# Cross-attention and feed-forward: output weights loaded later, batch 1's Q and K projected ahead of the first scores, a bias product on 32 columns

**Profile.** How to read it: one execution, slowest core, us unless ns; L and a number is a source line. 1 busy time by engine, 2 the same in 40 slices (tenths; PEclk the granted TensorE clock), 3 DMA queues, 4 the chain that set the end, 5 groups by cost and what they waited for, 6 DMA issues and landing times. The chain is left out here.

```text
span 420.1 us, 9125 instructions
## 1 busy us (share of the span) xinstructions
PE 406.5 (97%) x3612; PEld 317.8 (76%) x3612; DVE 259.5 (62%) x518; ACT 169.7 (40%) x374; POOL 56.8 (14%) x97
## 2 busy tenths in 40 slices
PE   8899999999999999998989999999999999999996
PEld 8786667777777777776767777788878888888875
DVE  3764778889899898879897567654422224122212
ACT  3532256656546465655765652442311111111110
POOL 2404212123122122212221000000000000000000
PEclk9999999999999999999999999999999999999999
DMA  9977785756767764777532352552200005000002
GB/s 227 370 230 252 238 272 176 232 180 205 251 203 221 241 215 109 243 243 240 156 105 86 97 172 79 152 175 56 91 11 0 2 0 200 2 0 0 2 0 100
DMA packets 61922, 61.25 MB, mean 146 GB/s; under 512 B 6600, under 2 KB 49608, under 8 KB 59816
## 3 DMA queue, kind: packets, MB, share of 16 engines
q1 hardware_dynamic: 58872, 60.11, 45.7%
q0 software_dynamic: 2048, 0.54, 0.6%
q10 hardware_dynamic: 960, 0.02, 0.1%
HBM read 41.11 MB, written 19.92 MB: 145 GB/s over the span
## 5 line engine op out<-in xcount | busy, mean ns | idle before, releaser
L622 ACT ACTIVATE PT<-PS 128x512 f32<-128x512 f32 x128 | 69.6, 595 | 69.4 <-PE PS L994 67.4
L789 DVE TENSOR_REDUCE mx<-PS 128x4 f32<-128x512 f32 x128 | 82.2, 684 | 16.4 <-PE PS L985 16.0
L579 POOL DMA_DIRECT2D Qst<-nmT x64 | 36.8, 579 | 147.4 <-ACT nmT L588 147.1
L985 PEld LDWEIGHTS PS<-Kst,Qst 24*128 24x128 f32 x512 | 33.3, 185 | 24.9 <-issue 18.8
L766 DVE SCALAR_TENSOR_TENSOR cin<-xin,PS 128x512 f32<-128x512 f32 (+1 forms) x22 | 15.1, 687 | 59.3 <-ACT xin L608 59.3
L985 PE MATMUL PS<-Kst,Qst 24*128 24x128 f32 x512 | 42.3, 283 | 1.7 <-DVE mx L789 1.0
L994 PE MATMUL PS<-Qst,Kst 26*128 26x128 f32 x512 | 42.3, 283 | 0.0
L608 ACT ACTIVATE xin<-PS 128x512 f32<-128x512 f32 (+1 forms) x22 | 13.1, 597 | 66.1 <-PE PS L917 64.0
L1017 PE MATMUL PS<-PT,Vpad 128*32 128x128 f32 x1024 | 37.9, 277 | 0.4 <-ACT reg L629 0.4
L917 PE MATMUL PS<-x2H,gH 128*128 128x512 f32 (+1 forms) x88 | 35.1, 399 | 1.5 <-DVE kq L774 1.1
L917 PE MATMUL PS<-x2H,uH 128*128 128x512 f32 (+1 forms) x88 | 34.9, 396 | 0.0
(11 more groups left out here) (125 smaller groups left out, 782.2 us busy)
## 6 DMA issues: line engine op xcount, KB each, us to landing
stack_scratch<-kqH SPq DMA_DIRECT2D x32, 256.0 KB, 2.9
Kst<-stack_scratch SPq DMA_DIRECT2D x8, 1024.0 KB, 5.2
Qst<-stack_scratch SPq DMA_DIRECT2D x8, 1024.0 KB, 5.2
stack_scratch<-kqL SPq DMA_DIRECT2D x16, 256.0 KB, 3.2
fin<-in_WgT_dram SPq DMA_DIRECT2D x10, 256.0 KB, 3.6
fin<-in_WuT_dram SPq DMA_DIRECT2D x10, 256.0 KB, 3.9
fin<-in_WdT_dram SPq DMA_DIRECT2D x10, 256.0 KB, 3.6
cin<-in_ctxT_dram SPq DMA_DIRECT2D x8, 256.0 KB, 5.1
```

The costliest lines, as they stand in the source:

```text
L579: pool.dma_start(Qst[slot(j[1])][RROWS + p:P:SLOT, u, :, :].bitcast(F32), nmT[q % 2][4 * M * p:4 * M * (p + 1), :].bitcast(F32)).then_inc( ...
L622: act.activation(PT[e % PTN][:, k, :, :], PS[:, 2 + k, :].rearrange("p (c t) -> p c t", c=4), ACT.Exp, scale=DK ** -0.5).then_inc(exp_read ...
L789: dve.tensor_reduce(mx[:, 2 * i + k, :], PS[:, k, :].rearrange("p (m t) -> p m t", m=M), AX.X, ALU.max, negate=True).then_inc(max_ready, 1)
L985: last = pe.matmul(PS[:, h, m * S:m * S + S], Q[SLOT * q:SLOT * q + RROWS, u, m, :], K[SLOT * q:SLOT * q + RROWS, u, m, :], start=True, st ...
```

**Starting point.**

| | before |
|---|---|
| median of 3 runs | 421.79 us (421.15 to 422.35) |
| the profiled execution | 421.92 us, its span 420.1 us |
| PE busy | 406.5 us (97%) |
| DVE busy | 259.5 us (62%) |
| ACT busy | 169.7 us (40%) |
| POOL busy | 56.8 us (14%) |
| granted TensorE clock | 1.0 |
| a load of Qst, 1 MB, issue to landing | 5.2 us (median of 8) |

**Task.**

```python
def proj(x, W, bias):
    y = x @ W.T + bias
    y = y.reshape(b, s, H, dk, M)
    return jnp.transpose(y, (0, 2, 1, 3, 4))
...
qh, kh, vh = (interfere(qh), interfere(kh), interfere(vh))   # x + 0.1*amp*einsum(x, interference)
scores = jnp.einsum('bhqdm,bhkdm->bhqkm', qh, kh) / math.sqrt(dk)
weights = jax.nn.softmax(scores, axis=3)
out = jnp.einsum('bhqkm,bhkdm->bhqdm', weights, vh)
out = jnp.transpose(out, (0, 2, 1, 3, 4)).reshape(b, s, dm)
return out @ Wo.T + bo
...
x = x + _L0_xattn_ref(_layernorm(x, axis=-1), ctx_4096, ctx_4096, ...)
x = x + _L0_ffn_ref(_layernorm(x, axis=-1), L0_ffn_W_gate, L0_ffn_W_up, L0_ffn_W_down)
```

**Modification.** The load of the output weights (1 MB) and of the output bias leaves the start of the DMA queue and goes behind Q's first stack load, on a tile of its own place in memory. Their high part is made in step 3 and their low part in four pieces in steps 5, 7, 9 and 11. Batch 1's K and Q projections and K's transposes go ahead of step 0, V's projection of batch 0 from step 2 to steps 0 and 1. A projection of batch 0 waits for each block of its weights instead of the last. The bias product goes from step -1 to step 9 and is made in 16 matmuls of 32 columns at four column positions, each 128 wide, instead of 4 of 128 columns, 512 wide; its result goes through HBM to be spread over the partitions again. PSUM banks before step 0 go to the least recently used.

```diff
-SECOND = dict(stack_k=0, load_k=2, half_q=0, proj_q=1, stack_q=2, load_q=4, half_v=5, proj_v=6)
+SECOND = dict(stack_q=1, load_k=2, load_q=4, half_v=5, proj_v=6)
...
                 ("xT", 0), ("vpad",), ("xin", 0), *W(QW)[:1], ("stack", KW, 0), ("stack_load", KW, 0), *W(QW)[1:],
-                ("split_ctx", 1), ("norm", 1), ("proj", QW, 0), *W(VW)[:1], ("stack", QW, 0), ("stack_load", QW, 0)):
+                ("split_ctx", 1), ("proj", QW, 0), *W(VW)[:1], ("stack", QW, 0), ("stack_load", QW, 0), ("norm", 1)):
         place(-2, *job)
-    for job in (("xn", 1), *W(VW)[1:2], ("bias", VW), *W(VW)[2:3], ("xT", 1), ("xin", 1), *W(VW)[3:], ("cin", 1),
-                ("biasT",), ("proj", KW, 1), ("Wo",), ("bias_dot",)):
+    for job in (*W(VW)[1:2], ("xn", 1), ("bias", VW), *W(VW)[2:], ("xT", 1), ("xin", 1), ("cin", 1), ("Wo_load",), ("spare", 1),
+                ("proj", KW, 1), ("half", QW, 1), ("biasT",), ("stack", KW, 1), ("proj", QW, 1)):
         place(-1, *job)
-    place(1, "bias_out")
-    place(2, "proj", VW, 0)
+    place(0, "half", VW, 0)
+    place(1, "proj", VW, 0)
+    place(3, "Wo")
+    for k, g in enumerate((5, 7, 9, 11)):
+        place(g, "wo_low", k)
+    place(9, "bias_dot")
+    place(10, "bias_out")
+    place(11, "bias_row")
+    place(13, "bias_load")
...
-        if n < alone:
-            BANK[j] = n % 8
-        elif j[0] == "bias_dot":
-            BANK[j] = 3
-        elif n < before:
-            BANK[j] = 2 + n % 6
-        elif j[0] in ("proj", "out", "gate", "up"):
+        if n < before:
+            free = range(0 if n < alone else 2, 8)
+            BANK[j] = min(free, key=lambda k: max((i for i in range(n) if BANK[banked[i]] == k), default=k - 8))
+        elif j[0] in ("proj", "out", "gate", "up", "bias_dot"):
             BANK[j] = 5
...
-            sp.dma_start(Wn[3][:, :, :], columns(WoT)).then_inc(w_in[3], 16)
-            sp.dma_start(bob[:, :], bo).then_inc(bo_in, 16)
...
+                    if j[0] == "Wo_load":
+                        sp.dma_start(Wn[3][:, :, :], columns(WoT)).then_inc(w_in[3], 16)
+                        sp.dma_start(boq[:, :], bo).then_inc(bo_in, 16)
+                    if j[0] == "bias_row":
+                        ended(sp, "bias_out")
+                        sp.dma_start(bod, boq[0:P:32, :]).then_inc(bias_written, 16)
+                    if j[0] == "bias_load":
+                        sp.wait_ge(bias_written, 16)
+                        sp.dma_start(bob[:, :], bod.rearrange("q c -> (q c)").unsqueeze(0).broadcast_to([P, D])
+                                     ).then_inc(bob_in, 16)
...
                     if e == 0:
-                        ended(act, "bias_out")
-                        act.wait_ge(wo_low, 1)
+                        multiplied(act, "biasT")
...
                 for i in range(n) if part is None else part:
+                    if ready is not None:
+                        ended(pe, *ready, i)
...
-                if b == 0:
-                    ended(pe, "W", w, KB - 1)
...
                         for k in range(KB):
-                            last = pe.matmul(ps, bvT[:, k, :], Wn[3][:, k, :], start=(k == 0), stop=(k == KB - 1))
+                            for c in range(KB):
+                                last = pe.matmul(ps[32 * c:32 * c + 32, 0:P], bvT[:, k, 0:32],
+                                                 Wn[3][:, k, c * P:c * P + P], start=(k == 0), stop=(k == KB - 1),
+                                                 tile_position=(0, 32 * c))
```

More of the change, by code:

```diff
@@ L59 @@
 REGION = (7, 9, 10, 11, 13, 14)
-WITHIN = ("shift", "norm", "xn", "resid", "stats2", "norm2", "h", "split_ctx", "stack_load", "xin", "cin", "xres", "x1",
+WITHIN = ("shift", "norm", "xn", "resid", "stats2", "norm2", "h", "split_ctx", "xin", "cin", "stack_load", "xres", "x1",
           "x2", "stack", "norm_out", "oT", "xT", "x2T", "hl", "ffw", "half", "proj", "half_out", "out",
@@ L132, in plan @@
                     place(t + when["proj_" + name], "proj", w, b)
-                place(t + when["stack_" + name], "stack", w, b)
+                if "stack_" + name in when:
+                    place(t + when["stack_" + name], "stack", w, b)
                 place(t + when["load_" + name], "stack_load", w, b)
@@ L168, in build @@
     steps, at = plan()
-    NO_BANK = ("vpad", "bias_out", "split_ctx", "norm", "xn", "resid", "stats2", "norm2", "Wo", "ffw", "ffw_load", "x2_load", "gate", "up",
+    NO_BANK = ("vpad", "Wo_load", "spare", "wo_low", "bias_row", "bias_load", "bias_out", "split_ctx", "norm", "xn", "resid", "stats2", "norm2", "Wo", "ffw", "ffw_load", "x2_load", "gate", "up",
                "half", "half_out", "half_gate", "half_up", "h", "hl", "stack_load", "xin", "cin", "xres", "x1", "x2")
@@ L215, in build @@
         x2d = nc.dram_tensor("x2_scratch", [2, B, P, KB, S], F32, kind="Internal").ap()
+        bod = nc.dram_tensor("bias_scratch", [KB, P], F32, kind="Internal").ap()
         x1d = nc.dram_tensor("x1_scratch", [B, S, D], F32, kind="Internal").ap()
@@ L258, in build @@
         Wn = [None] * 4
-        for w in (2, 3, 0, 1):
+        for w in (VW, KW, QW):
             Wn[w] = sbp(f"Wn{w}", [P, KB, D])
@@ L277, in build @@
         bob = sb("bob", [P, D])
+        boq = sb("boq", [P, P])
         Vpad = [sb(f"Vpad{i}", [P, H, M, 32]) for i in range(2)]
+        prep = ExitStack()
+        Wn[3] = alloc(prep)("Wn3", [P, KB, D])
+        prep.close()
         xres = sb("xres", [P, D])
@@ L317, in build @@
         two.close()
-        mix_in, bias_in, bo_in = [sem(n) for n in ("mix_in", "bias_in", "bo_in")]
+        mix_in, bias_in, bo_in, bias_written, bob_in = [
+            sem(n) for n in ("mix_in", "bias_in", "bo_in", "bias_written", "bob_in")]
         wkq_in = [[sem(f"wkq_in{w}{k}") for k in range(KB)] for w in range(2)]
@@ L473, in _ @@
                             sp.dma_start(rows[:, part], src[w][:, :, :].bitcast(F32)).then_inc(stack_written[w], 16)
+                    if j[0] == "Wo_load":
[8 more added lines that the diff above has]
+                                     ).then_inc(bob_in, 16)
+                    if j[0] == "spare":
+                        spare_rows(b)
                     if j[0] == "stack_load":
@@ L480, in _ @@
                         if b == 1:
-                            multiplied(sp, "bias_dot")
-                            sp.wait_ge(wo_low, 1)
+                            multiplied(sp, "W", VW, KB - 1)
                         if b >= RING:
@@ L487, in _ @@
                                      ).then_inc(stack_in[w][r], 16)
-                        if (w, b) == (QW, 0):
-                            spare_rows(1)
                     if j[0] == "xres":
+                        if b == 0:
+                            multiplied(sp, "bias_dot")
+                            sp.wait_ge(wo_low, KB)
                         since(sp, x2n_ready, b)
@@ L560, in _ @@
                         power(j[1])
-                    if j[0] == "Wo":
-                        pool.wait_ge(act_done, ACTED[j])
-                        pool.tensor_tensor(WL[3][:, :, :], Wn[3][:, :, :], WH[3][:, :, :].bitcast(F32), ALU.subtract
+                    if j[0] == "wo_low":
+                        k = j[1]
+                        pool.wait_ge(act_done, ACTED[("Wo",)])
+                        pool.tensor_tensor(WL[3][:, k, :], Wn[3][:, k, :], WH[3][:, k, :].bitcast(F32), ALU.subtract
                                            ).then_inc(wo_low, 1)
@@ L827, in _ @@
                         dve.wait_ge(bo_in, 16)
-                        dve.tensor_tensor(bob[:, :], PS[:, BANK[("bias_dot",)], :], bob[:, :], ALU.add).then_inc(dve_done, 1)
+                        dve.tensor_tensor(boq[:, :], PS[:, BANK[("bias_dot",)], 0:P], boq[:, :], ALU.add).then_inc(dve_done, 1)
                     if j[0] == "split_ctx":
@@ L873, in _ @@
                         dve.wait_ge(xres_in, 16 * (b + 1))
+                        dve.wait_ge(bob_in, 16)
                         dve.tensor_tensor(xres[:, :], xres[:, :], bob[:, :], ALU.add).then_inc(resid, 1)
@@ L911, in _, with product @@
         def _(pe):
-            def product(out_, lhs, rhs, n, part=None):
+            def product(out_, lhs, rhs, n, part=None, ready=None):
                 for i in range(n) if part is None else part:
+                    if ready is not None:
+                        ended(pe, *ready, i)
                     for k, (l, r) in enumerate(((0, 0), (0, 1), (1, 0))):
@@ L930, in projection @@
                     X = (cH[b % 2], cL[b % 2])
-                return product(ps, lambda p, i: X[p][:, i, :], lambda p, i: (WH, WL)[p][w][:, i, :], KB, part)
+                return product(ps, lambda p, i: X[p][:, i, :], lambda p, i: (WH, WL)[p][w][:, i, :], KB, part,
+                               ("W", w) if b == 0 else None)
             def output(b, part):
                 ended(pe, "oT", b)
-                pe.wait_ge(wo_low, 1)
```

(6 more changed lines are left out.)

**Outcome.** Faster: a run takes 0.61% less time than it did.

| | before | changed |
|---|---|---|
| median | 421.44 us (420.18 to 425.14, 20 runs) | 419.37 us (416.08 to 423.38, 20 runs) |
| ratio, 95% interval | | 0.9939 [0.9923, 0.9955] |
| the profiled execution | 421.92 us, span 420.1 us | 416.08 us, span 414.3 us |
| PE busy | 406.5 us | 402.4 us |
| DVE busy | 259.5 us | 259.2 us |

The changed kernel is faster by 0.6%, 2.6 us. The changed kernel was measured twice more beside the kernel before, with ratios of 0.9919 [0.9893, 0.9946] (4 executions) and 0.9920 [0.9895, 0.9945] (6 executions). The 28 executions of the three sets that count have a median of 418.92 us.

What follows compares the result with a forecast made beforehand. TensorE was taken to bound the kernel where the change acts, with VectorE runner-up in steps 0 to 4. The sum was 421.8 - 2.5 - 2.3 + 1.0 = 418.0 us, range 416.3 to 420.0.

Steps and rivals of the forecast that it cites:

- The bias product, 3.59 us to an estimated 1.1 us, minus 2.5 us: Ahead of the first scores: 16 narrow matmuls at four column positions need about 1.1 us, not 3.59, taking off 2.5 us.
- The waits at the start, 2.3 us in all: Before and in steps 0 to 4: 1.46 us block wait gone, half of 0.80 and about half of 0.93 us idle.
- in time: At the first scores: Q's stack load should land near 34.4 us, ahead of scores starting near 35.5 us.
- Moving batch 1's Q and K work ahead is neutral by itself: Ahead of the first scores: some 3.4 us of work takes the bias product's place, with no gain of its own.
- The first five steps of scores (steps 0 to 4) at VectorE's pace, 12 us, giving back 1 us: Steps 0 to 4, with 3.4 us less TensorE work, take about 12 instead of 14.86 us; costs about 1 us.
- The split output weights and bias round trip have slack: Output weights made in parts and the bias result's trip through HBM: claimed to have slack, no time counted.
- The strongest way to slower: Column groups don't overlap, steps 0 to 4 lose 3.4 us, weights' wait moves to Q's stack: about 425 us; slower 0.03.

**Why the prediction was right, and where its steps were not.**

The prediction was 418.0 us, from a gain of 3.8 us. The measured time was 419.37 us against 421.44 us, a ratio of 0.9939 [0.9923, 0.9955], which is 2.6 us: the direction and the range held, the gain was a third smaller than forecast. That the time lies in the range is in part luck: the forecast took off 1.0 us of gain for a cost that didn't come, and left out a new wait of 0.6 us on average and a lower clock of 0.7 us.

**The main cause of the gain.** TensorE is the engine that sets the time, and takes its work in order. The change takes 2.5 us of bias product out of it, removes waits of 1.46 and 0.80 us ahead of the first scores, and fills the time in which Q's stack is still on its way with 3.2 us of batch 1's work. Counted from the same row of the preparation, the first scores start 2.68 us earlier and the first five steps of scores take 11.64 us in place of 14.86 us, for 1.27 us given back later, 1.08 us of it by the moved product. That is 4.6 us in the profiled pair, at full clock. Four of the five profiles in which the work ahead of the scores is that of the changed kernel had a further wait of 0.63 to 0.90 us at the first scores, which leaves about 3.9 us. That agrees with the executions within their spread: a straight line through time against mean granted clock meets full clock at 417.6 us for the changed kernel (28 executions) and at 421.1 us for the kernel before (31 executions whose clock is on record), 3.5 us apart, known to about half a microsecond.

**The bias product, 3.59 us to an estimated 1.1 us, minus 2.5 us: right.** It took 1.08 us. With the product wide again in the same step, it took 3.60 us and the kernel 421.83 us against 418.34 us beside it (418.92 us over all 28 executions of the changed kernel); of these 2.9 to 3.5 us, 0.9 us was a wait that this experiment's own edit made. The Trainium skill, in "TensorE: Matmul & The Clock Gate", section "Why this matters for your kernels", says that products with few output columns run concurrently when each writes its own group of 32 partitions of PSUM; the trace agrees, with 16 products of 32 columns, 128 wide (32 records), in 1.08 us, where 16 records of 128 columns, 128 wide, take 1.95 us.

**The waits at the start, 2.3 us in all, of which 1.46 us from not waiting for the last block of weights: mis-sized.** The other 0.8 us were half of a wait of 0.80 us and half of the idle time in the first five steps of scores. The traces show Q's first projection 1.76 us earlier, and the 0.80 us wait gone whole, but no less idle time in the five steps (0.95 against 0.93 us). With the wait for the last block put back alone, the projection came 1.73 us later again, but the kernel took 419.06 us against 418.34 us beside it, 0.7 us (against all 28 executions of the changed kernel 0.1 us), and the first scores came 0.8 to 1.0 us later against four of five profiles. What was missed is the next thing in the queue: Q's stack. Its load takes 4.8 to 5.0 us, and TensorE now arrives up to 0.9 us ahead of it. It wasn't "in time" with 1 us to spare, as forecast from a landing at 34.4 us and scores at 35.5 us; TensorE was there first in four of five profiles.

Earlier work on TensorE hardly brought that load forward. Counted from the same row of the preparation, it was asked for at 20.67 us before the change and at 19.59, 20.36, 20.58, 20.46 and 20.64 us in those five profiles, though Q's projection stood 1.76 us earlier. The load waits for Q's parts to be written to HBM, and the last of those writes took 3.4 us before the change and 4.1 to 5.1 us after it, as it now follows closer behind the 1 MB load of K's stack (3.8 us behind it before, 2.4 to 3.1 us after). With the wait put back the last write followed 5.4 us behind and landed in 3.2 us. That the two transfers hold each other up is read from these rows; no run moved K's load to test it.

**"Moving batch 1's Q and K work ahead is neutral by itself": wrong.** With that work put back behind the first scores, V's projection of batch 0 back in its old step and the rest of the change kept, the kernel took 422.30 us against 418.34 us beside it, 4.0 us more (3.4 us more than all 28 executions of the changed kernel), and slower than the kernel before. TensorE then stood 4.36 us waiting for Q's stack, which landed at about the same time as before the change (25.8 against 25.5 us, counted from the same row of the preparation). Before the change the waits of 1.46 and 0.80 us and the first half of the bias product, about 1.7 us from 33.78 us to the landing near 35.4 us, had passed in that time. Once they are taken away, something must take their place, or they turn into a wait. It is worse than a wait: the granted clock fell to 0.50 in it, and the five steps behind took 16.92 us at 0.85 in place of 14.86 us. So taking TensorE's work and waits away ahead of the scores paid only together with the move. The Trainium skill, in "TensorE: Matmul & The Clock Gate", section "HAM oscillation — how this bites in real kernels", says that long waits for a DMA between groups of products put the array back to half rate and that the next group then starts cold; the trace agrees, with that fall in a wait of 4.36 us and with the scores' row at 1.11 us in place of 0.66 us.

**The first five steps of scores (steps 0 to 4) at VectorE's pace, 12 us, giving back 1 us: right in length, wrong in the cost.** They took 11.64 us with VectorE busy 10.82 us of them, and TensorE's waits for VectorE in them were 0.54 and 0.31 us. But they lost 3.24 us of TensorE's work and got 3.22 us shorter, so the move gave nothing back; with VectorE's 11.95 us of before as a floor the cost was set too high, as VectorE, too, had 1.1 us less to do there. That these steps have little room below is borne out by 11 more transposes on TensorE in them: they made it busy for 11.74 us and the steps 11.84 us long.

**"The split output weights and bias round trip have slack": right but for a small part.** TensorE waited 0.50, 0.32 and 0.40 us at scores behind these five steps, against 0.15 us before. The profile names the transfer of the row maxima for the third alone; the other two stand where such a transfer is due, issued 5 to 6 us ahead and landing in 4.6 to 5.5 us. GpSimd, which issues it, now also makes the weights' low part in pieces, but it had been idle for 2.77 us or more ahead of each of these issues, so the pieces don't delay the issue. The DMA engines were busier (a share of 1.06 in steps 0 to 4 and 0.84 in the 15 us behind them, against 0.72 and 0.68 before). Whether that slows the transfer wasn't tried. The bias product's sum on VectorE kept TensorE waiting for 0.2 us at most.

**What the prediction didn't have: the granted clock.** It took full clock for granted, as the profile showed it. Over the 31 and 28 executions named above the mean clock was 0.9971 before and 0.9951 after, and 1 of 31 against 6 of 28 lay at 0.992 or lower (8 of 30 with the two long executions of the changed kernel). At full clock the gain is 3.5 us, on the mean of the executions 2.8 us (421.76 to 418.95 us); so about 0.7 us goes to the clock. One place where it falls is shared by both kernels' order of work, two waits of 0.46 and 0.54 us close together at 188 to 194 us. The other was seen only with batch 1's work moved ahead: in two of six such profiles it fell in step 3, with TensorE busy only 1.20 and 1.31 us in 2 us there or just ahead of it, in the steps that the change had thinned, and one such fall costs 2.8 us. Filler in those steps didn't change the spread of clocks in six executions, so that this thinning is the cause was argued and not shown.

The strongest way to slower, column groups that don't overlap together with all filler lost to VectorE, didn't come. The nearest thing to it, the change without the move ahead, is indeed slightly slower than the kernel before (ratio 1.0034), but through Q's stack and the clock.

**What to carry to other kernels.**

Before a piece of work is taken off the critical engine, ask what it hid: here half of a 3.6 us product stood in the time of a 1 MB transfer, and taking it and two waits away paid only because other work took their place. A transfer does not come earlier by as much as the work ahead of it does: ask what else is in the queue when it starts. A wait that vanishes is worth what remains once the next wait in the queue has grown; read the second wait, too, before the first is priced. And where single microseconds count, compare traces from a row behind the start, and at equal granted clock, not by their spans.

**What the runs showed of the hardware.**

- The same row of 32 records at TensorE's start took 3.81 to 5.01 us in eight profiles, and the column of the granted clock showed 1.00 in that stretch where it was read, before and after the change. That alone is over 1 us of difference between two profiles.
- In a wait of 4.36 us the granted clock fell to 0.50, and it stayed there for about 5 us of dense work behind it, until 40 to 41 us.
- Three writes of 256 KB to HBM, the last of them issued 5.4 us behind a 1 MB load, had that last one land in 3.2 us; issued 2.4 to 2.5 us behind the load, it took 4.8 to 5.3 us.
- The granted clock also fell with no long wait at all: in a stretch of 2 us with TensorE busy 1.2 to 1.3 us, and behind two waits of 0.46 and 0.54 us, in some executions and not in others of the same kernel.
- Mean granted clocks of a run and its time go together: a straight line has 265 us per unit of clock for the changed kernel and 232 us for the kernel before, so a clock of 0.99 is 2.3 to 2.7 us.
